# A graph-transformer layer: control of the edge segments, loads and weight splits reordered around the k/v stage

## What was changed

In the first stage all of x is requested before the destinations; the first part of the control on VectorE (`control_chunks`) moves from behind scale group 0 to behind group 2, and the rest from behind groups 1 and 3 to behind group 3, GpSimd's gather of rows for it from tile 15 to tile 26. The first weights' splits move from tile 22 to 30 (GpSimd: 23 to 31). The loads of weights 3 and 4 are issued ahead of the stores of the normalised rows, and batch b of these stores waits for transpose 8b - 4. In the k/v stage a low part now stands two tiles behind its high part, and each later load is issued two weights ahead in place of one. The indices of tiles 2 and 3 are loaded between the stores, the loop over the rest starts behind the last store. The means and variances get a place for every tile (`lmv`). No arithmetic changes. The diff, without some of its context and the changed signatures:

```diff
@@ -382,14 +382,13 @@
         EARLY_W = 3
-        BESIDE = {1: ["w 3 0"], 3: ["w 3 1"]}
-        for n in range(EARLY_W + 1, len(weights)):
-            freed = LB * (n - EARLY_W)
+        BESIDE = {6: ["loadxa 0", "hot 0 0"], 13: ["agg 0 0"], 14: ["hot 0 1"], 23: ["agg 0 1", "loadxa 1"],
+                  24: ["hot 1 0"], 33: ["agg 1 0"], 34: ["hot 1 1"], 43: ["agg 1 1"]}
+        for n in range(EARLY_W, len(weights)):
             for i in range(2):
-                BESIDE.setdefault(min(freed + 2 * i, TILES - 1), []).append(f"w {n} {i}")
-        for j, names in {6: ["loadxa 0", "hot 0 0"], 13: ["agg 0 0"], 14: ["hot 0 1"], 23: ["agg 0 1", "loadxa 1"],
-                         24: ["hot 1 0"], 33: ["agg 1 0"], 34: ["hot 1 1"], 43: ["agg 1 1"]}.items():
-            BESIDE[j] = BESIDE.get(j, []) + names
+                at = max(1, LB * (n - EARLY_W)) + 2 * i
+                for key, j in (("hi", at), ("lo", at + 2)) + ((("load", at + 3),) if i == 1 else ()):
+                    BESIDE.setdefault(min(j, TILES - 1), []).append(f"{key} {n} {i}")
@@ -397,8 +396,8 @@
...
                     n = int(arg[0])
-                    if key == "w":
-                        weight_fn(n, int(arg[1]))
+                    if key in ("hi", "lo", "load"):
+                        weight_fn(key, n, int(arg[1]))
                     elif key == "loadxa":
@@ -411,11 +410,11 @@
...
-        def pair_program(eng, tile_fn, start=0):
+        def pair_program(eng, tile_fn, start=0, loop_from=1):
...
                 tile_fn(u, 0, u)
-            with eng.Fori(1, TILES // 2) as r:
+            with eng.Fori(loop_from, TILES // 2) as r:
                 for u in range(2):
@@ -482,14 +481,14 @@
...
+            for b in range(2, LBATCHES):
+                sp.dma_start(ln_x(b), ln_batch(x_d, b)).then_inc(s_lx[b + 1], 16)
...
+            sp.wait_ge(s_lzero, 1)
+            sp.dma_start(ln_x(LBATCHES), ln_batch(x_d, LBATCHES)).then_inc(s_lx[LBATCHES + 1], 16)
             sp.dma_start(d_cur, dst_d[0:P * CHUNKS].rearrange("(p c) -> p c", p=P)).then_inc(s_dst, 16)
...
             sp.dma_start(d_last, w["last_dst"].broadcast_to([TILES, CHUNKS])).then_inc(s_dst, 16)
-            for b in range(2, LBATCHES):
-                sp.dma_start(ln_x(b), ln_batch(x_d, b)).then_inc(s_lx[b + 1], 16)
...
-            sp.wait_ge(s_lzero, 1)
-            sp.dma_start(ln_x(LBATCHES), ln_batch(x_d, LBATCHES)).then_inc(s_lx[LBATCHES + 1], 16)
             load_w(0)
@@ -502,7 +501,7 @@
...
                     load_w(2)
-                elif b == 3:
+                elif b == 4:
@@ -560,14 +559,16 @@
...
                 table_complete()
+            load_w(EARLY_W)
+            load_w(EARLY_W + 1)
             sp.wait_ge(s_lxn, TILES)
             for b in range(LBATCHES + 1):
+                wait_tile(sp, s_mt, LB * b - LB // 2)
                 sp.dma_start(ln_batch(xn_d, b), ln_x(b)).then_inc(s_xst[b], 16)
-                if b == 1:
-                    load_w(EARLY_W)
-            load_w(EARLY_W + 1)
+                if b in (2, 3):
+                    indices(b, 1, b % 2)
             sp.dma_start(wo[:, :, :], w["wo"].rearrange("(k p) n -> p k n", p=P)).then_inc(s_wo, 16)
-            pair_program(sp, indices, 2)
+            pair_program(sp, indices, 2, 2)
@@ -614,7 +615,7 @@
...
                 table_lo(tile)
-                if tile == 2 * LB - 1:
+                if tile == 3 * LB + 2:
@@ -622,7 +623,7 @@
...
                             bounds_check=CHUNKS, oob_is_err=False).then_inc(s_row[n], 16)
-                elif tile == 3 * LB - 1:
+                elif tile == 4 * LB - 1:
                     weight_lo(0)
@@ -684,21 +685,22 @@
...
-            def weight_beside(n, i):
...
-                act.wait_ge(s_wload[n % 2], 16 * loaded_pieces(n))
-                if n > EARLY_W and i == 0:
...
-                    b = n - EARLY_W - 1
-                    act.wait_ge(s_mt, ln_tiles(b))
-                    act.wait_ge(s_xst[b], 16)
-                hi, whole = parts(n, 0)[i]
-                act.activation(hi, whole, ACT.Copy).then_inc(s_whi, 1)
-                if EARLY_W < n < len(weights) - 1 and i == 0:
...
-                    act.wait_ge(s_wlo2, PIECES[n] - PIECES[EARLY_W])
-                    for source, to in staged(n + 1):
-                        act.dma_start(to, source).then_inc(s_wload[(n + 1) % 2], 16)
+            def weight_beside(key, n, i):
...
+                if key == "hi":
+                    act.wait_ge(s_wload[n % 2], 16 * loaded_pieces(n))
+                    if n > EARLY_W and i == 0:
...
+                        b = n - EARLY_W - 1
+                        act.wait_ge(s_mt, ln_tiles(b))
+                        act.wait_ge(s_xst[b], 16)
+                    hi, whole = parts(n, 0)[i]
+                    act.activation(hi, whole, ACT.Copy).then_inc(s_whi, 1)
+                elif key == "load" and n + 2 < len(weights):
...
+                    act.wait_ge(s_wlo2, PIECES[n + 1] - PIECES[EARLY_W])
+                    for source, to in staged(n + 2):
+                        act.dma_start(to, source).then_inc(s_wload[n % 2], 16)
@@ -715,7 +717,7 @@
...
                         table_hi(tile - 1)
-                    if tile == 3 * LB - 2:
+                    if tile == 4 * LB - 2:
                         weight_hi(0)
@@ -1235,15 +1237,15 @@
...
                 for t in range(nt):
-                    l_inc(dve.bn_aggr(lmv[:, t, :], lstat[:, first + t, :]))
+                    l_inc(dve.bn_aggr(lmv[:, first + t, :], lstat[:, first + t, :]))
                 l_wait()
-                l_inc(dve.tensor_scalar(lv[:, 0:nt], lmv[:, 0:nt, 1], LN_EPS, TABLE_SCALE ** -2, ALU.add, ALU.mult))
+                l_inc(dve.tensor_scalar(lv[:, 0:nt], lmv[:, first:stop, 1], LN_EPS, TABLE_SCALE ** -2, ALU.add, ALU.mult))
                 l_wait()
                 rsqrt(lv[:, 0:nt], lrs[:, first:stop], lt[:, 0:nt], l_inc, l_wait)
-                dve.scalar_tensor_tensor(out=lnm[:, first:stop], in0=lmv[:, 0:nt, 0], scalar=-1.0, in1=lrs[:, first:stop],
+                dve.scalar_tensor_tensor(out=lnm[:, first:stop], in0=lmv[:, first:stop, 0], scalar=-1.0, in1=lrs[:, first:stop],
                                          op0=ALU.mult, op1=ALU.mult).then_inc(s_lrs, 1)
-            between = {0: [control_chunks], 1: [control_edges], 3: [control_most, small_values]}
+            between = {2: [control_chunks], 3: [small_values, control_edges, control_most]}
             for tile in range(*LN_GROUPS[0]):
@@ -1274,6 +1276,7 @@
...
+            dve.wait_ge(s_most, 1)
             extra = dve.value_load(most[0:1, 0:1], min_val=0, max_val=MAX_EXTRA)
@@ -1294,8 +1297,10 @@
...
-            def weight_beside(n, i):
...
+            def weight_beside(key, n, i):
...
+                if key != "lo":
+                    return
                 dve.wait_ge(s_whi, PIECES[n] + i + 1)
```

More of the change, by code:

```diff
@@ L198, in gps_layer @@
         lstat = sb("lstat", [P, TILES, 6])
-        lmv = sb("lmv", [P, LN_MOST, 2])
+        lmv = sb("lmv", [P, TILES, 2])
         lv = sb("lv", [P, LN_MOST])
@@ L483, in _ @@
             sp.dma_start(ln_x(1), ln_batch(x_d, 1)).then_inc(s_lx[2], 16)
-            sp.dma_start(d_cur, dst_d[0:P * CHUNKS].rearrange("(p c) -> p c", p=P)).then_inc(s_dst, 16)
-            sp.dma_start(d_next, dst_d[1:P * CHUNKS + 1].rearrange("(p c) -> p c", p=P)).then_inc(s_dst, 16)
-            sp.dma_start(d_last, w["last_dst"].broadcast_to([TILES, CHUNKS])).then_inc(s_dst, 16)
             for b in range(2, LBATCHES):
@@ L492, in _ @@
             sp.dma_start(ln_x(LBATCHES), ln_batch(x_d, LBATCHES)).then_inc(s_lx[LBATCHES + 1], 16)
+            sp.dma_start(d_cur, dst_d[0:P * CHUNKS].rearrange("(p c) -> p c", p=P)).then_inc(s_dst, 16)
+            sp.dma_start(d_next, dst_d[1:P * CHUNKS + 1].rearrange("(p c) -> p c", p=P)).then_inc(s_dst, 16)
+            sp.dma_start(d_last, w["last_dst"].broadcast_to([TILES, CHUNKS])).then_inc(s_dst, 16)
             load_w(0)
@@ L1095, in _ @@
             transposes_mix(1, 1)
-            mix_program(pe, mix_tile, lambda n, i: None, stage)
+            mix_program(pe, mix_tile, lambda key, n, i: None, stage)
             for j in range(TILES - 2, TILES):
```

## The computation

```python
xn  = layernorm(x)
agg = segment_sum(xn[src], dst)                       # 106250 gathered rows
gnn = relu(((1 + eps) * xn + agg) @ W1 + b1) @ W2 + b2
q, k, v = xn @ wq + bq, xn @ wk + bk, xn @ wv + bv     # 8 heads of 32
q, k = elu(q) + 1, elu(k) + 1
kv, k_sum = sum over all nodes of k^T v, sum of k      # linear attention: needs every node
mix = (q @ kv) / (q . k_sum + 1e-6) @ wo + bo
x = x + gnn + mix
# 8 experts, top 2 chosen by a router, each gelu(t @ w1[e] + b1[e]) @ w2[e] + b2[e], on t = layernorm(x)
out = x + sum over the two chosen experts of their weight * expert(t), plus t
```

## Baseline

| what | us |
|---|---|
| time, median of 3 runs (lowest, highest) | 1377.39 (1374.81, 1380.11) |
| the profiled execution, its span | 1377.74, 1375.9 |
| busy: TensorE, VectorE, ScalarE, GpSimd | 1188.5, 937.8, 705.4, 885.5 |
| the gather's 882 indirect DMAs on GpSimd: busy, idle before them | 842.2, 317.3 |
| mean granted TensorE clock over the span | 0.965 of full |
| first matmul of the k/v stage starts at | 82.65 |

### Profiler output for the unedited kernel

The page is one execution under the profiler, slowest core; times in us unless marked ns, Lnnn a source line. Parts: engine busy times, 40 slices in busy tenths (PEclk is TensorE's granted clock), DMA queues, the critical chain, the costliest instruction groups (busy, mean ns, idle before and its releaser), DMA issues.

```text
span 1375.9 us, 27204 instructions
## 1 busy us (share of the span) xinstructions
PE 1188.5 (86%) x8447; PEld 1035.5 (75%) x8447; DVE 937.8 (68%) x3259; ACT 705.4 (51%) x1462; POOL 885.5 (64%) x958
## 2 busy tenths in 40 slices
PE   0037989698999999989999899999999999999997
PEld 0026767477878888878888788888887888888887
DVE  5415564576875787768777677777677875787664
ACT  2555555255455545554556355654464454545554
POOL 2567665277777777777777777777777777771000
PEclk9998999799999999999999999999999999999999
DMA  8258333244444444444444444444444444441000
GB/s 276 87 186 292 114 115 106 66 129 124 125 130 130 133 123 130 134 125 125 127 138 127 121 129 135 131 127 122 136 128 128 127 129 130 128 128 48 20 12 12
DMA packets 109904, 169.69 MB, mean 123 GB/s; under 512 B 31369, under 2 KB 81271, under 8 KB 109814
## 3 DMA queue, kind: packets, MB, share of 16 engines
q0 software_dynamic: 42400, 115.71, 29.4%
q10 hardware_dynamic: 31120, 29.30, 6.9%
q1 hardware_dynamic: 36294, 23.75, 5.8%
HBM read 149.49 MB, written 19.20 MB: 123 GB/s over the span
## 4 chain that ended last, share of the span: by engine, by line
POOL 45%; PE 21%; issue 19%; DVE 5%; DMA 4%; ACT 3%; SPq 2%; POOLq 0%; ACTq 0%; DVEq 0%
POOL ring L633 44%; PE bank L948 6%; PE bank L961 5%; PE bank L882 4%; PE bank L915 4%; PE bank L925 1%; SPq L565 1%; ACT lx L714 1%; DMA stage_w<-in_we 1%; DMA lx<-in_x 1%; DVE lstat L1232 1%; DMA ring<-table_scratch,idx_stage 1%; ACT ring L709 1%; DVE onehot L1269 1%; PE bank L974 1%
## 5 line engine op out<-in xcount | busy, mean ns | idle before, releaser
L633 POOL DMA_INDIRECT ring<-table_scratch,idx_stage x882 | 842.2, 955 | 317.3 <-issue 273.0
L961 PE MATMUL bank<-we,wkv 128*128 128x256 f32 (+1 forms) x2352 | 338.4, 294 | 9.0 <-DVE wkv L1337 6.1
L961 PEld LDWEIGHTS bank<-we,wkv 128*128 128x128 f32 (+1 forms) x2352 | 305.2, 194 | 25.9 <-ACT wkv L781 7.9
L948 PE MATMUL bank<-tokT,we 128*128 128x256 f32 (+1 forms) x2400 | 319.9, 284 | 0.0
L948 PEld LDWEIGHTS bank<-tokT,we 128*128 128x128 f32 x2400 | 299.0, 191 | 0.0
L882 PE MATMUL bank<-ring,onehot 128*128 128x512 f16 x882 | 218.3, 386 | 30.8 <-DMA ring<-table_scratch,idx_stage 21.1
L1337 DVE TENSOR_TENSOR wkv<-bank,wkv 128x512 fp32r<-128x512 f32 (+1 forms) x200 | 135.2, 676 | 136.3 <-ACT wkv L781 136.3
L775 ACT ACTIVATE bank<-bank,be 128x256 f32<-128x256 f32 (+1 forms) x400 | 160.3, 439 | 75.9 <-PE bank L948 75.3
L1378 DVE SCALAR_TENSOR_TENSOR area<-bank,comb,area 128x256 f32<-128x256 f32 (+1 forms) x392 | 168.8, 471 | 13.2 <-PE bank L961 12.7
L1269 DVE TENSOR_SCALAR onehot<-iota_h,dst_rel 128x128 f16<-128x128 f16 x882 | 159.9, 277 | 3.5
L882 PEld LDWEIGHTS bank<-ring,onehot 128*128 128x128 f16 x882 | 76.3, 99 | 113.0 <-issue 32.9
(11 more groups left out here) (149 smaller groups left out, 1519.9 us busy)
## 6 DMA issues: line engine op xcount, KB each, us to landing
ring<-table_scratch,idx_stage POOLq DMA_INDIRECT x882
area<-xn_scratch ACTq DMA_DIRECT2D x48, 256.0 KB
table_scratch<-ring SPq DMA_DIRECT2D x6, 1024.0 KB, 4.8
xn_scratch<-lx SPq DMA_DIRECT2D x6, 1024.0 KB, 13.4
area<-in_x ACTq DMA_DIRECT2D x24, 256.0 KB
out<-area ACTq DMA_DIRECT2D x24, 256.0 KB
lx<-in_x SPq DMA_DIRECT2D x5, 1024.0 KB, 14.2
stage_w<-in_we ACTq DMA_DIRECT2D x12, 256.0 KB, 3.1
```

The costliest lines, as they stand in the source:

```text
L633: pool.indirect_dma_start(out=ring[:, u, j, :].bitcast(F32), out_offset=None, in_=table_d.bitcast(F32), in_offset=bass.IndirectOffsetOnAxi ...
L948: last = pe.matmul(tokens(halves(bank_), s)[:, half], weight[:, wp, k, half * P:(half + 1) * P], tokens(act_parts[:, ap], s)[:, k], start= ...
L961: last = pe.matmul(halves(bank_)[0:r, t, :], act_parts[:, ap, k, t * P:t * P + r], weight[:, wp, k, :], start=n == 0, stop=n == len(pairs) ...
```

## On the chip

The edit saved 2.5% of the run time.

The kernel after takes 1343.28 us (median of three, 1341.56 to 1345.62) against 1377.39: a ratio of 0.9754, 95% interval 0.9715 to 0.9792, so 34 us faster. The profiled execution has a span of 1339.5 us in place of 1375.9, with a mean granted TensorE clock of 0.976 in place of 0.965.

The account below looks back on a forecast made before the run. GpSimd's gather was taken to set the pace after k/v, its last wait held by a late start and TensorE's k/v stage. 19 us of start plus 26 us of TensorE's loss gave 45 us: 1332 us, range 1314 to 1354.

Parts of the forecast that it names:

- the gather sets the pace from the end of k/v on: GpSimd's 18 indirect DMAs per tile, one every 1.25 to 1.29 us, pace the kernel; the end moves with the last ring-half wait.
- the k/v stage and the first gather come 19 us earlier: First stage: control behind group 2 readies scales for ScalarE; 21.3 less some 2 us for GpSimd's issues; gather starts about 75.
- the 21.3 us of ScalarE's idle time: First stage: ScalarE's 5.6 and 15.8 us idle for scales, laid to VectorE standing 12.2 us for the control's gathered rows.
- the earlier start is a gain at all: The about 19 us earlier start was counted in full at the last blocking sum, 272 - 19 - 26 = 227.
- TensorE's loss in k/v shrinks by 26 us: K/v stage: earlier loads and low parts two tiles back take 26 of TensorE's 28.9 us lost to late k features.
- the gather may wait some 10 us for tile 4's indices: Gather: tile 4's indices stand behind the last store; a wait of some 10 us there would give 1342 us.
- the 1342 named for this case: Forecast time in us if the gather waits some 10 us for tile 4's indices behind the last store.
- the 45 us: Whole predicted gain at the gather's last blocking sum, from 272 to 227 us, giving 1332 us.
- The way to a slower kernel: Late control and throttled stores delay indices and gather: 45 us lost, gather 8 us later, 1385 us; slower 0.03.

## Afterwards

### Why the prediction was right in direction and range, and where it was off

What made the kernel 34 us faster is that TensorE finishes the k/v stage and the fifth tile's sum earlier: that sum ends at 234.1 us in place of 272.3, and all that follows, the 774 remaining gather DMAs at 1.258 us each and TensorE's closing steps, takes 1104.6 us after and 1102.8 before. Earlier start: 9.6 of the 38.2 us. Shorter stage: 28.6.

- **That the gather sets the pace from the end of k/v on, and that the end moves with its last wait.** Right. In ten kernels the stretch from the start of tile 6's gather, the last that waits for a ring half, to the last gather DMA took 971.4 to 977.9 us, while its start moved between 234.2 and 273.1.
- **That the k/v stage and the first gather come 19 us earlier, as ScalarE no longer idles for scales.** This step missed in size. The first gather came 14.7 us earlier (93.88 to 79.23), the k/v stage 9.6 (82.65 to 73.03), and it is the latter that counts. The forecast took nearly all of the 21.3 us of ScalarE's idle time (5.6 and 15.8), and put both down to VectorE standing 12.2 us for the control's gathered rows. The 5.6 us were over at 32.4 us, before that stand began at 33.3; they came from the 5.7 us of control work ahead of the scales. And two things were left out. 7.9 us of idle time stayed: 2.4 for a table store, and 1.9 and 3.6 for scales, whose chains on VectorE, with statistics of later tiles between their steps as before, took 8.5 and 9.1 us where they had taken 6.5 and 6.4. So normalising ended 13.2 us earlier. And TensorE, which needs the last value of the control ahead of its first transposes, then started 3.7 us behind the last normalised tile, where before it started 0.15 us behind it. The control moved to the end of VectorE's list had become what ends last (`most` at 71.10 us). That this value holds TensorE is read from the code's order and from the traces: in the kernel after, the first matmul comes 0.9 us behind the end of TensorE's read of it, and with only the first stage's part or with earlier indices added 0.8 us behind. No run took the value away.
- **That the earlier start is a gain at all.** Shown: with the first stage's part of the change alone (x requested first, the control moved back) the kernel took 1362.2 us against 1378.2 (0.984 to 0.991), and the gather waited 23.7 us for the fifth sum as before, so its own start was not what counted.
- **That TensorE's loss in k/v shrinks by 26 us through earlier loads and low parts set back.** The stage did get 28.6 us shorter, but the forecast counted 26 of the 28.9 us of waits, and only 18.3 of these went (28.9 to 10.6): that term was sized too large. What made up for it was a term the forecast did not have: 8.4 us came from TensorE's own work running faster. 6.0 of them lie ahead of the first sum, where the mean granted clock was 0.84, between full speed (2.4 GHz) and its lower level (1.2 GHz), and became 1.00 when the stall of 10.3 us and those behind it went. That the total came near is luck in this respect. With the k/v stage's part of the change alone (loads earlier, low parts set back, stores in step) the kernel took 1355.5 us against 1378.2. The Trainium skill, TensorE: Matmul & The Clock Gate, "Part 1: The HAM clock gate", says that the clock is gated by how busy the array has been lately. The traces agree as far as they go: in the kernel with only two weight loads moved ahead, six projections took 2.86 us behind a stall of 3.05 us instead of the usual 1.65, though behind another stall of 3.04 us they took 1.64.
- **Which part of it.** The loads of weights 3 and 4 taken out from behind the 6.4 MB of stores gave most: with them alone the kernel took 1365.9 us against 1378.2, and the gather's last wait ended 16 of the k/v part's 26 us earlier. Setting low parts back matters only where VectorE would stand for a high part or where one-hots share the tile: on top of the loads it gave some 5 us at the gather's last wait in the trace, which the times do not show (1361.6 us, a ratio of 0.985 to the kernel before, with an interval that overlaps the 0.991 of the loads alone), and in the kernel after, where one-hots come ahead of the splits, undoing it cost nothing (1343.0). Letting each batch of stores wait for its transposes gave nothing that the times show (1343.1 without). The Trainium skill, PSUM — Partial Sum Buffer, "Engine vs sequencer instructions", calls the queues of ScalarE, VectorE and GpSimd strict FIFO. The trace of the kernel with only the two loads moved agrees: VectorE waited 0.9 us for a low part with 3.2 us of one-hots behind it in its list.
- **That the gather may wait some 10 us for tile 4's indices, and that this costs as much.** The wait came, 16.8 us, and cost little: with these indices loaded earlier a wait of 15.9 us stood at tile 6 instead, and the kernel took 1339.1 us, 4 us less, which the intervals don't part from nothing. So the agreement of 1343 with the 1342 named for this case is chance: what was missing of the 45 us was the start, which brought 9.4 us less than counted, while the k/v stage brought 2.6 more.
- **The way to a slower kernel,** stores and late control that hold the gather, did not come: the control's lateness cost 3.7 us of a gain, the stores nothing.

Sum as it was: 9.6 + 28.6 = 38.2 us at the last blocking sum, less 0.5 in the gather's run and 1.3 at the end, gives the 36.4 us between the spans; predicted were 19 + 26 = 45.

What stays open: how some 4 of the k/v part's 26 us divide between loads issued two weights ahead (2.1 us are seen at the last tile, where the staged weight is no longer waited for) and stores in step (2.4 us ahead of the first sum, seen only with the late start of the k/v stage), and whether earlier indices are worth anything.

### What to carry to other kernels

Where two engines wait for each other, ask for each removed wait what would be waited for next: a wait of 16.8 us on the pacing engine was worth under 5, because the other engine's path ended at the same time. When a chain is moved out of one engine's way, look at who reads its last value: moved behind everything, it can become what starts the next stage. And a load that everyone needs in 10 us does not belong behind megabytes of stores in the same issuing list: the stall of 10.3 us that came of it here was paid again in the clock, with the next six projections at 2.91 us in place of 1.65.

### What the runs showed of the hardware that was not expected

- In the gather's run, 773 steps from one indirect DMA to the next took 972.0 to 972.6 us in five of ten profiled kernels (1.258 us each, of which the first rows show 0.95 busy and 0.30 between), and 971.4 to 977.9 in the others, whose transfers and sums were the same. What makes the difference is not shown.
- The same six 512-column projections of TensorE took 1.64 to 1.65 us behind every stall of 1.4 to 1.6 us for k features, in all ten profiled kernels. Behind stalls of 2.0 to 3.2 us they took anything from 1.64 to 2.91 us: 2.55 and 1.65 behind stalls of 2.04 and 2.00 us, 2.86 and 1.64 behind stalls of 3.05 and 3.04 us, in each case in one execution.
